# One level of a Strassen-type product in a linear layer with low-rank adapters: 7 half-size products for 8

## The diff under test

The main product of two chunks with W is taken as a 2 x 2 block product and done by a Strassen-type scheme with 7 products of half the size in each dimension. A11 to A22 are the quarters of W (first index: half of the outputs; second: half of the contraction), B11 to B22 those of x (first index: half of the contraction; second: which chunk of the pair). The sums are S3 = A11 - A21, S2 = A22 - S3, S1 = A21 + A22, S4 = A12 - S2 on GpSimd, once, and T1 = B12 - B11, T2 = B22 - T1, T3 = B22 - B12, T4 = B21 - T2 on VectorE, for each of the two pairs of chunks. Each of the seven products is again three matmuls for a pair of tiles (4 x 4 x 3 = 48 matmuls of 128x128 by 128x512). A11B11, S2T2, S3T3 and A22T4 add up in four banks `g`, which VectorE reads after each of them; A12B21, S1T1 and S4B22 use four banks `h`, A12B21 alone and the other two in one sum. The first two reads of `g` bring the bias and x along, the additions from `h` follow. The adapter's first product now lies in one of the four banks `h`, and its second product is added to the sums where the combination needs it (for S4B22 and S1T1 with a difference of the adapter's rows for one chunk). High and low parts of the x blocks go through a ring of 8 tiles; low parts of x come from VectorE in the first pair and GpSimd in the second. The adapter's rows are fetched by ordinary transfers at an address read from the index, where they were gathered by indirect ones. All loops are unrolled.

```diff
+SUPERS = CHUNKS // 2
...
+RING = 8
...
+A11B11, A12B21, S2T2, S1T1, S3T3, A22T4, S4B22 = range(7)
+ONTO = (S2T2, S3T3, A22T4, S4B22)
+B11, B12, B21, B22 = range(4)
...
+        x_sb = sb("x_sb", [P, 4, HALF, N])
+        x_hi = sb("x_hi", [P, RING, N], F32R)
+        x_lo = sb("x_lo", [P, RING, N], F32R)
+        t2 = sb("t2", [P, HALF, N])
+        fa = sb("fa", [P, HALF, N])
+        fb = sb("fb", [P, HALF, N])
         bias_sb = sb("bias_sb", [P, TILES])
...
+        W_SOURCE = {A11B11: a11, A12B21: a12, S2T2: lambda k: fb[:, k, :], S1T1: a21, S3T3: a11, A22T4: a22, S4B22: a12}
+        def x_source(p, k):
+            if p in (S2T2, A22T4):
+                return t2[:, k, :]
+            return x_sb[:, {A11B11: B11, A12B21: B21, S1T1: B11, S3T3: B12, S4B22: B22}[p], k, :]
...
+            for k in range(HALF):
+                load_x(0, B11, k)
+                load_w(0, k, a11(k))
...
+            for k in range(HALF):
+                load_w(1, k, a12(k))
+                load_x(0, B21, k)
+            slots = slots_of(0, 0)
+            load_a(0, 0, slots)
+            load_b(slots)
+            for k in range(HALF):
+                load_w(2, k, a21(k))
+                load_w(3, k, a22(k))
+                load_x(0, B12, k)
+                load_x(0, B22, k)
+            slots = slots_of(0, 1)
+            load_a(0, 1, slots)
+            sp.wait_ge(b_split, 1)
+            load_b(slots)
...
+            for k in range(HALF):
+                low(A12B21, k)
+            for k in range(HALF):
+                pool.wait_ge(w_hi_done[A11B11], k + 1)
+                pool.wait_ge(w_lo_done[A11B11], k + 1)
+                pool.wait_ge(w_loaded[2][k], 16)
+                nc.gpsimd.tensor_tensor(a11(k), a11(k), a21(k), ALU.subtract).then_inc(s3_done, 1)
+                pool.wait_ge(w_loaded[3][k], 16)
+                pool.wait_ge(s3_done, k + 1)
+                nc.gpsimd.tensor_tensor(fb[:, k, :], a22(k), a11(k), ALU.subtract).then_inc(s2_done, 1)
+            for k in range(HALF):
+                nc.gpsimd.tensor_tensor(a21(k), a21(k), a22(k), ALU.add).then_inc(s1_done, 1)
+            for k in range(HALF):
+                pool.wait_ge(s2_done, k + 1)
+                pool.wait_ge(w_lo_done[A12B21], k + 1)
+                nc.gpsimd.tensor_tensor(a12(k), a12(k), fb[:, k, :], ALU.subtract).then_inc(s4_done, 1)
+            for k in range(HALF):
+                low(S3T3, k)
+            for k in range(HALF):
+                low(A22T4, k)
+            for k in range(HALF):
+                low(S4B22, k)
+            for s in range(1, SUPERS):
+                for p in range(7):
+                    for k in range(HALF):
+                        n = x_tile(s, p, k)
+                        pool.wait_ge(ring_read, n - RING + 1)
+                        pool.wait_ge(x_hi_done[p], HALF * s + k + 1)
+                        nc.gpsimd.tensor_tensor(x_lo[:, n % RING, :], x_source(p, k),
+                                                x_hi[:, n % RING, :].bitcast(F32), ALU.subtract
+                                                ).then_inc(x_lo_done[p], 1)
...
+            for k in range(HALF):
+                act.wait_ge(x_loaded[B11][k], 16)
+                high_x(0, A11B11, k)
+                act.wait_ge(w_loaded[0][k], 16)
+                high_w(A11B11, k)
+            for k in range(HALF):
+                act.wait_ge(w_loaded[1][k], 16)
+                high_w(A12B21, k)
+                act.wait_ge(x_loaded[B21][k], 16)
+                high_x(0, A12B21, k)
             b_sign(0, 0)
...
+            def make_t1(s, k):
+                dve.wait_ge(x_loaded[B12][k], 16 * (s + 1))
+                dve.wait_ge(x_hi_done[A11B11], HALF * s + k + 1)
+                dve.wait_ge(x_lo_done[A11B11], HALF * s + k + 1)
+                dve.wait_ge(hp_done, 2 * s + 1)
+                dve.wait_ge(g_read, 16 * s + k + 1)
+                nc.vector.tensor_tensor(x_sb[:, B11, k, :], x_sb[:, B12, k, :], x_sb[:, B11, k, :], ALU.subtract
+                                        ).then_inc(t1_done, 1)
+            def make_t2(s, k):
+                dve.wait_ge(x_loaded[B22][k], 16 * (s + 1))
+                dve.wait_ge(t1_done, HALF * s + k + 1)
+                if s >= 1:
+                    dve.wait_ge(x_hi_done[A22T4], HALF * s)
+                    dve.wait_ge(x_lo_done[A22T4], HALF * s)
+                nc.vector.tensor_tensor(t2[:, k, :], x_sb[:, B22, k, :], x_sb[:, B11, k, :], ALU.subtract
+                                        ).then_inc(t2_done, 1)
+            def make_t3(s, k):
+                dve.wait_ge(hp_done, 2 * s + 2)
+                dve.wait_ge(g_read, 16 * s + 4 + k + 1)
+                nc.vector.tensor_tensor(x_sb[:, B12, k, :], x_sb[:, B22, k, :], x_sb[:, B12, k, :], ALU.subtract
+                                        ).then_inc(t3_done, 1)
+            def make_t4(s, k):
+                dve.wait_ge(x_loaded[B21][k], 16 * (s + 1))
+                dve.wait_ge(x_hi_done[S2T2], HALF * s + k + 1)
+                dve.wait_ge(x_lo_done[S2T2], HALF * s + k + 1)
+                nc.vector.tensor_tensor(t2[:, k, :], x_sb[:, B21, k, :], t2[:, k, :], ALU.subtract
+                                        ).then_inc(t4_done, 1)
...
+            def f1(s, j):
+                dve.wait_ge(g_done, 16 * s + j + 1)
+                if s >= 1:
+                    dve.wait_ge(fa_stored, s * 2 * HALF * 16)
+                nc.vector.scalar_tensor_tensor(out=fa[:, j, :], in0=g[j][:], scalar=bias_sb[:, j:j + 1],
+                                               in1=x_sb[:, B11, j, :], op0=ALU.add, op1=ALU.add).then_inc(g_read, 1)
+            def c11(s, j):
+                dve.wait_ge(h_done, 12 * s + j + 1)
+                nc.vector.tensor_tensor(fa[:, j, :], h[j][:], fa[:, j, :], ALU.add).then_inc(h_read, 1)
+            def f2(s, j):
+                dve.wait_ge(g_done, 16 * s + 4 + j + 1)
+                if s == 0:
+                    dve.wait_ge(s4_done, j + 1)
+                    dve.wait_ge(w_hi_done[S2T2], j + 1)
+                    dve.wait_ge(w_lo_done[S2T2], j + 1)
+                else:
+                    dve.wait_ge(fb_stored, s * HALF * 16)
+                nc.vector.scalar_tensor_tensor(out=fb[:, j, :], in0=g[j][:], scalar=bias_sb[:, j:j + 1],
+                                               in1=x_sb[:, B12, j, :], op0=ALU.add, op1=ALU.add).then_inc(g_read, 1)
+            def f3(s, j):
+                dve.wait_ge(g_done, 16 * s + 8 + j + 1)
+                dve.wait_ge(fa_stored, (2 * s + 1) * HALF * 16)
+                nc.vector.scalar_tensor_tensor(out=fa[:, j, :], in0=g[j][:], scalar=bias_sb[:, HALF + j:HALF + j + 1],
+                                               in1=x_sb[:, B22, j, :], op0=ALU.add, op1=ALU.add).then_inc(g_read, 1)
+            def c22(s, j):
+                dve.wait_ge(h_done, 12 * s + 4 + j + 1)
+                dve.wait_ge(g_read, 16 * s + 8 + j + 1)
+                nc.vector.tensor_tensor(fa[:, j, :], h[j][:], fa[:, j, :], ALU.add).then_inc(h_read, 1)
+            def c21(s, j):
+                dve.wait_ge(g_done, 16 * s + 12 + j + 1)
+                dve.wait_ge(t4_done, HALF * s + j + 1)
+                nc.vector.scalar_tensor_tensor(out=x_sb[:, B21, j, :], in0=g[j][:],
+                                               scalar=bias_sb[:, HALF + j:HALF + j + 1], in1=x_sb[:, B21, j, :],
+                                               op0=ALU.add, op1=ALU.add).then_inc(g_read, 1)
+            def c12(s, j):
+                dve.wait_ge(h_done, 12 * s + 8 + j + 1)
+                nc.vector.tensor_tensor(fb[:, j, :], h[j][:], fb[:, j, :], ALU.add).then_inc(h_read, 1)
...
+            for k in range(HALF):
+                low_x(0, A11B11, k)
+                low_w(A11B11, k)
+            for k in range(HALF):
+                low_x(0, A12B21, k)
+            dve.wait_ge(bias_loaded, 16)
+            for j in range(HALF):
+                f1(0, j)
+            split_b(0, 0)
+            add_h(0, 0)
+            for k in range(HALF):
+                make_t1(0, k)
+                make_t2(0, k)
+                if k == 0:
+                    hs_low(0, 0)
+                low_w(S2T2, k)
+                low_x(0, S2T2, k)
+            for j in range(HALF):
+                c11(0, j)
+            diff_b(0)
+            for k in range(HALF):
+                low_w(S1T1, k)
+                low_x(0, S1T1, k)
+            add_h(0, 1)
+            split_b(0, 1)
+            hs_low(0, 1)
+            for j in range(HALF):
+                f2(0, j)
+            for k in range(HALF):
+                make_t3(0, k)
+            for k in range(HALF):
+                low_x(0, S3T3, k)
+            for k in range(HALF):
+                make_t4(0, k)
+            for k in range(HALF):
+                low_x(0, A22T4, k)
+            for j in range(HALF):
+                f3(0, j)
+                c22(0, j)
+            for k in range(HALF):
+                low_x(0, S4B22, k)
```

(249 more changed lines are left out.)

364 lines of the change are left out of this document (174 added, 190 removed).

## What the kernel has to compute

```python
base_out = jnp.einsum('bti,oi->bto', x, W) + b
A = lora_As[adapter_mapping]
Bm = lora_Bs[adapter_mapping]
lora_h = jnp.einsum('bti,bir->btr', x, A)
lora_out = jnp.einsum('btr,bro->bto', lora_h, Bm)
return x + base_out + lora_out * 2.0
```

## Where the time went without the edit

| | before |
|---|---|
| median of 3 runs | 202.41 us (202.18 to 202.85) |
| time of the profiled execution | 202.39 us |
| its span in the trace | 200.5 us |
| TensorE busy with matmuls | 194.7 us (97%) |
| VectorE busy | 60.3 us (30%) |
| ScalarE busy | 35.0 us (17%) |
| GpSimd busy | 42.2 us (21%) |
| mean granted TensorE clock | 0.996 |
| chain that ended last | PE 94%, DMA 3%, SPq 1%, DVE 1% |

### Its profile

The page is one execution under the profiler, slowest core; times in us unless marked ns, Lnnn a source line. Parts: engine busy times, 40 slices in busy tenths (PEclk is TensorE's granted clock), DMA queues, the critical chain, the costliest instruction groups (busy, mean ns, idle before and its releaser), DMA issues.

```text
span 200.5 us, 2587 instructions
## 1 busy us (share of the span) xinstructions
PE 194.7 (97%) x945; PEld 155.8 (78%) x945; DVE 60.3 (30%) x110; ACT 35.0 (17%) x61; POOL 42.2 (21%) x41
## 2 busy tenths in 40 slices
PE   7799999999999999999999999999999999999993
PEld 4588877888888886888888886788888888688881
DVE  1798846611120003541130000661112000364111
ACT  3243824600200001810110000560020000110000
POOL 0600000995000000598100000099500000000000
PEclk9999999999999999999999999999999999999998
DMA  4999555334348000072517300033331000007111
GB/s 118 340 395 387 180 183 235 134 145 131 116 116 356 3 0 0 0 265 78 183 52 268 150 0 0 0 147 141 105 129 52 0 0 0 0 0 261 52 52 52
DMA packets 9750, 24.21 MB, mean 121 GB/s; under 512 B 1424, under 2 KB 1424, under 8 KB 9360
## 3 DMA queue, kind: packets, MB, share of 16 engines
q1 hardware_dynamic: 8784, 20.98, 28.8%
q0 software_dynamic: 960, 3.15, 4.8%
HBM read 15.74 MB, written 8.39 MB: 120 GB/s over the span
## 4 chain that ended last, share of the span: by engine, by line
PE 94%; DMA 3%; SPq 1%; DVE 1%; issue 0%
PE acc L333 86%; PE h L362 4%; PE acc L337 4%; DMA x_sb<-w 3%; SPq L129 0%; DVE x_sb L318 0%; DVE w_hi L278 0%; SPq L133 0%; SPq L130 0%; SPq L132 0%
## 5 line engine op out<-in xcount | busy, mean ns | idle before, releaser
L333 PE MATMUL acc<-x_hi,w_hi 128*128 128x512 f32 x256 | 84.7, 392 | 0.5 <-DVE w_hi L278 0.5
L333 PE MATMUL acc<-x_hi,w_lo 128*128 128x512 f32 x256 | 84.3, 390 | 0.8 <-DVE w_lo L272 0.8
L333 PE MATMUL acc<-x_lo,w_hi 128*128 128x512 f32 x256 | 84.2, 390 | 0.0
L333 PEld LDWEIGHTS acc<-x_hi,w_hi 128*128 128x128 f32 x256 | 47.9, 188 | 13.0 <-issue 2.3
L333 PEld LDWEIGHTS acc<-x_hi,w_lo 128*128 128x128 f32 x256 | 48.0, 188 | 11.2 <-DVE w_lo L272 1.3
L333 PEld LDWEIGHTS acc<-x_lo,w_hi 128*128 128x128 f32 x256 | 48.1, 188 | 10.0
L191 POOL TENSOR_TENSOR x_lo<-x_sb,x_hi 128x512 fp32r<-128x512 f32 x24 | 30.2, 1295 | 92.7 <-ACT x_hi L199 92.7
L318 DVE SCALAR_TENSOR_TENSOR x_sb<-acc,bias_sb,x_sb 128x512 f32<-128x512 f32 x32 | 22.5, 746 | 60.0 <-PE acc L337 60.0
L306 DVE SCALAR_TENSOR_TENSOR hq<-h,hq 32x256 f32<-32x256 f32 x24 | 10.1, 422 | 70.3 <-ACT hq L221 69.7
L199 ACT ACTIVATE x_hi<-x_sb (+1 forms) x32 | 17.9, 622 | 12.0 <-DMA x_sb<-x 11.8
L221 ACT ACTIVATE hq<-h 32x256 f32<-32x256 f32 x8 | 3.0, 373 | 78.8 <-PE h L362 78.7
(11 more groups left out here) (19 smaller groups left out, 20.5 us busy)
## 6 DMA issues: line engine op xcount, KB each, us to landing
out<-x_sb SPq DMA_DIRECT2D x32, 256.0 KB, 2.1
x_sb<-x SPq DMA_DIRECT2D x3, 2048.0 KB, 7.7
x_sb<-w SPq DMA_DIRECT2D x16, 256.0 KB, 7.1
x_sb<-x SPq DMA_DIRECT2D x8, 256.0 KB, 6.7
a_raw<-lora_a,a_at POOLq DMA_INDIRECT x8, 2.7
b_raw<-lora_b,b_at POOLq DMA_INDIRECT x4, 4.3
idx_sb<-idx SPq DMA_DIRECT2D x1, 4.0 KB, 3.3
bias_sb<-bias SPq DMA_DIRECT2D x1, 4.0 KB, 3.0
```

The lines of the kernel that those rows point to most:

```text
L333: nc.tensor.matmul(acc[BANK[j]][:], w_part[:, k, j * P:(j + 1) * P], x_part[:, buf, k, :], start=start, stop=False)
```

## A guess before measuring

The prediction took TensorE to bound the kernel: 202.4 us less 21.9 us for 96 matmuls gives 180.5, plus 9 us of new waits, 189.5 us. Range: 183.5 to 198 us, 8 times in 10.

## On the chip

Run time went up by 4.1%.

The kernel takes 210.55 us after the change (209.84 to 211.59, 4 runs) where the kernel before took 202.3: a ratio of 1.041, with a 95% interval of 1.036 to 1.046. The profiled execution took 211.59 us with a span of 209.8 us.

What follows compares the result with a forecast made beforehand.

Steps and rivals of the forecast that it cites:

- 96 main matmuls fewer: TensorE, whole kernel: 672 main matmuls of 768 remain; the 96 that go, at 0.228 us each, are worth 21.9 us.
- the time without new waits: Whole kernel: 202.4 us less 21.9 us of saved matmuls gives a median of 180.5 us.
- The second pair, for which it allowed 1 us: Second pair of chunks: GpSimd takes the low parts, 36 us, well under TensorE's 84; 1 us lost.
- the price of VectorE's work in the first pair: First pair: 56 sums and low parts at 0.68 us, 28 PSUM reads at about 0.75; about 69 us in some 85.
- Two smaller waits: First pair: adapter's second product waits for C11's reads behind S2T2's operations, 3 us; S3T3 for T3 and its split, 2 us.
- a late A of the adapter: After A11B11, near 17.6 us: the adapter's product needs A, loaded behind all of B21; a wait of about 3 us.
- The strongest way to the other side: First pair: VectorE and GpSimd slow each other by half, TensorE's clock drops; 25 us lost instead of 9, about 205 us.
- The chance of 0.07 for slower: Whole kernel: chance 0.07 of ending slower, against 0.91 for faster by over 0.3% and 0.02 for within 0.3%.
- the 9 us added: Waits added to 180.5 us: 3 for A, 3 for C11's reads, 2 before S3T3, 1 in the second pair.

## Afterwards

### Why the prediction was wrong

The main cause of the slowdown: in the first pair of chunks GpSimd's sums and low parts of W, which read SBUF, hold up VectorE's operations with two inputs in SBUF, on which the next products wait. With GpSimd kept busy for the same time but only writing (it filled the tiles with a constant, so W's sums and low parts were left out), the kernel took 190.5 us instead of 210.6; these operations of VectorE took 0.69 us instead of 1.6 to 1.8. The second cause, worth 7.2 us by itself and 8.8 after the first was taken out, is the transfer of the adapter's rows of B, which came 13 us after its issue. With both taken out (W's sums, and the right rows in three of B's four copies, were left out) the kernel took 182.1 us.

- That 96 main matmuls fewer are worth 21.9 us was right. The prediction put the time without new waits at 180.5 us, and the kernel with both causes taken out came within 1.6 us of that. The second pair, for which it allowed 1 us, had TensorE busy for 84.83 of 85 us.
- The step that failed is the price of VectorE's work in the first pair. The prediction took 0.68 us for each of the 56 sums and low parts, and so 3.5 us for one contraction tile of S2T2 (the third of the seven products) and 69 us for all of VectorE's work; the tile took 6.7 us, and VectorE was busy for 88.0 us in the first pair (the first 121 us), against 65.1 (the first 100 us) beside a GpSimd that only writes. The 0.68 us came from rows of the kernel before at a time when GpSimd did no such work. Where the two did overlap before, VectorE read an accumulator in PSUM and was not held up at all:

```profile
35.03 10.06 POOL L191 TENSOR_TENSOR x_lo<-x_sb,x_hi 128x512 fp32r<-128x512 f32 x8 [24.92 <-ACT x_hi L199]
...
36.52 3.38 DVE L318 SCALAR_TENSOR_TENSOR x_sb<-acc,bias_sb,x_sb 128x512 f32<-128x512 f32 x5 [1.88 <-PE acc L337]
```

  Five of VectorE's operations in 3.38 us beside GpSimd's eight: the overlap in the old profile was of a harmless kind, and said nothing about the new one.
- Two smaller waits came out near their size by luck: 3 us for the reads of the first finished block (C11) ahead of the adapter's second product (2.4 us measured) and 2 us before S3T3, the fifth product (2.4, and 1.0 for its low part). Both came from the held-up VectorE that the prediction had not foreseen: beside a GpSimd that only writes they were 0.3 us and none.
- The prediction allowed 3 us for a late A of the adapter and put B at nothing, without a reason; no row of the old profile has a transfer of B's new form. A came in time (0.2 us of wait). B came at 29 us, and the sum of the adapter's first product stood behind it in VectorE's queue: 7.7 us of wait. With the four copies of B read as 64 rows in succession, which puts wrong rows into three of them, the kernel took 203.4 us. Changing only the order, so that the sum came first, gave nothing (210.6 us): the matmuls that close the second of the seven products (A12B21), at which TensorE waited, need B too, the blocks of x behind B were late as well, and VectorE was held up by GpSimd until 56 us either way.
- The strongest way to the other side, as it was put, was right in kind and too small: VectorE and GpSimd slow each other "by half" and the clock drops, 205 us. They slowed by 2.3 to 2.6 times (VectorE) and 1.3 times (GpSimd). The changed kernel's span is 31.2 us above the old one less the saved matmuls: 21.7 us are added waits of TensorE, and of the other 9.5 about 6.7 are matmuls at half the clock, in three places after waits. The clock has no cause of its own: with the waits gone it stayed full. That 205 lies near the 210.6 measured is in part luck, since the late B, worth 7.2 us, was not in it. The chance of 0.07 for slower was far too low for a sum in which 5 of the 9 us added were prices of VectorE's work beside a busy GpSimd.
- GpSimd was no help in the first pair. With all its 32 operations moved to VectorE, in the one order that was tried, the kernel took 209.9 us, the same. A pair of operations takes the two engines 1.7 us side by side and VectorE alone 1.37 us. What a real kernel would have to do is to need fewer such operations there, or have them made where VectorE isn't already the one that TensorE waits for; neither was tried.

### What to carry to other kernels

Trading matmuls for elementwise sums pays only where the sums have room, and the room is to be counted in the worst stage, here the first pair, with splits of W, splits of x, block sums and reads of PSUM all at once, not as a share of the span. Take the price of an operation from a row in which the neighbour that the new kernel will have was at work, with operands in the same memories; if no row has that overlap, its cost is open, and the range has to be wide. A transfer whose form is new has no price in the old profile either. Before offloading to GpSimd, ask whether VectorE's operations at that time read two tiles of SBUF.

### What the runs showed of the hardware

- VectorE with two SBUF inputs and GpSimd reading SBUF go one for one: between 42 and 55 us four operations of each take 6.7 to 6.8 us, 1.7 us for one of each, where alone they take 0.69 and 1.29 us (1.98 together). The Trainium skill, SBUF — State Buffer, section "Who interferes with whom", says that a VectorE instruction with two SBUF inputs contends with a GpSimd instruction that reads SBUF, not with one that only writes it, and that one with at most one SBUF input, "outside the 2-port perf modes" (fast modes of VectorE), doesn't. The runs agree in all three: 1.6 to 1.8 us beside sums, 0.69 beside fills, and 3.38 us for five reads of PSUM beside GpSimd's sums. The Trainium skill, SBUF — State Buffer, section "SBUF: two separate sides", has the engine that starts first lock the shared ports for the whole instruction, which would make a pair at least 1.98 us, by the times of each alone; measured were 1.7, so a part of the two overlaps.
- The two transfers of B of a chunk, each 64 rows of 4 KB with 4 copies of 16 rows as source, had together some 4 packets in flight and took 10.7 us among the loads of W and x, and 6.2 to 7.0 us for the three later chunks; as 64 rows in succession they had 11 to 14 in flight and took 2.4 to 3.0 us. The Trainium skill, DMA: Bandwidth & Descriptors, section "Rules for kernel authors", says that "a leading zero-stride broadcast of c copies — confines the whole DMA to at most c engines". The packet counts agree with c = 4; no view of this case shows the engines themselves.
- The granted clock was 0.50 (1.2 of 2.4 GHz) from 33 to 35 us, with TensorE idle since 27 us. In the kernel with both causes out it was 1.00, so 2.4 GHz, in every stretch from 0 to 160 us, and 0.998 over the span.
